# Attention and gated MLP: thirteen attention blocks beside the weight jobs instead of eleven, the last quantising pass by token halves, a reordered first stage

**Trace summary.** The page is one execution under the profiler, slowest core; times in us unless marked ns, Lnnn a source line. Parts: engine busy times, 40 slices in busy tenths (PEclk is TensorE's granted clock), DMA queues, the critical chain, the costliest instruction groups (busy, mean ns, idle before and its releaser), DMA issues.

```text
span 2029.1 us, 27833 instructions; the slowest of 8 cores (2010.5 to 2029.1 us)
## 1 busy us (share of the span) xinstructions
PE 1868.8 (92%) x8960; PEld 674.8 (33%) x8960; DVE 1221.9 (60%) x1533; ACT 1488.0 (73%) x1669; POOL 229.6 (11%) x317
## 2 busy tenths in 40 slices
PE   4999999889999999999997777789999988899998
PEld 2544333333333333333332111122222222234443
DVE  3874977576666566666646888867676644302223
ACT  6853444468788888888889999999999999950000
POOL 0000000001111111111101111112111111220000
PEclk9999999999999999999999999999999999999999
DMA  6973112464444644464426666779999799932231
GB/s 160 235 175 94 58 61 79 143 205 131 145 125 127 198 142 143 130 178 141 132 88 207 244 214 213 265 238 283 318 316 321 237 276 269 294 96 81 99 117 68
DMA packets 169167, 357.13 MB, mean 176 GB/s; under 512 B 51012, under 2 KB 75588, under 8 KB 166980
## 3 DMA queue, kind: packets, MB, share of 16 engines
q1 hardware_dynamic: 150132, 300.56, 45.8%
q0 software_dynamic: 18896, 54.81, 10.4%
HBM read 208.24 MB, written 146.93 MB: 175 GB/s over the span
## 4 chain that ended last, share of the span: by engine, by line
PE 58%; DMA 19%; ACT 16%; DVE 5%; issue 1%; SPq 0%; DVEq 0%; ACTq 0%; POOLq 0%
PE P L638 15%; ACT pt L820 13%; DMA t_scr<-gtmp 10%; PE P L589 8%; PE P L710 8%; PE P L689 6%; PE P L655 6%; DMA gin<-t_scr 5%; PE P L567 4%; PE P L691 4%; PE P L727 3%; ACT gtmp L828 2%; DVE gtmp L1147 2%; PE P L632 2%; PE P L610 1%
## 5 line engine op out<-in xcount | busy, mean ns | idle before, releaser
L820 ACT ACTIVATE pt<-P,scbc 128x1024 bf16<-128x1024 f32 x1024 | 1076.3, 1292 | 8.3 <-PE P L657 8.3
L655 PE MATMUL P<-ktq 64*128 64x512 bf16 x1024 | 387.5, 379 | 104.2 <-ACT pt L820 58.5
L689 PE MATMUL P<-pt,vpair 128*128 128x512 bf16 x1024 | 400.4, 391 | 9.0 <-DVE ev L1074 8.5
L657 PE MATMUL P<-ktq 64*128 64x512 bf16 x1024 | 396.7, 388 | 0.0
L691 PE MATMUL P<-pt,vpair 128*128 128x512 bf16 x1024 | 389.8, 381 | 0.0
L638 PE MATMUL P<-x_q,wT 128*128 128x512 bf16 x1536 | 366.2, 382 | 1.6 <-ACT eb L799 1.1
L655 PEld LDWEIGHTS P<-ktq 64*128 64x128 bf16 x1024 | 94.5, 92 | 545.7 <-issue 539.0
L1043 DVE TENSOR_REDUCE amx<-eb 128x1 f32<-128x512 f32 x192 | 129.7, 682 | 211.0 <-ACT eb L799 211.0
L799 ACT ACTIVATE eb<-P 128x512 f32<-128x512 f32 x192 | 114.6, 597 | 146.3 <-PE P L638 132.9
L638 PEld LDWEIGHTS P<-x_q,wT 128*128 128x128 bf16 x1536 | 150.6, 99 | 186.6 <-issue 10.9
L689 PEld LDWEIGHTS P<-pt,vpair 128*128 128x128 bf16 x1024 | 98.1, 96 | 241.8 <-issue 241.1
(11 more groups left out here) (107 smaller groups left out, 1926.9 us busy)
## 6 DMA issues: line engine op xcount, KB each, us to landing
gin<-t_scr SPq DMA_DIRECT2D x96, 512.0 KB, 9.8
up_scr<-eb SPq DMA_DIRECT2D x96, 256.0 KB, 3.2
gate_scr<-eb SPq DMA_DIRECT2D x96, 256.0 KB, 2.8
gin<-gate_scr SPq DMA_DIRECT2D x48, 512.0 KB, 4.6
t_scr<-gout SPq DMA_DIRECT2D x48, 512.0 KB, 3.0
gout<-up_scr SPq DMA_DIRECT2D x48, 512.0 KB, 12.1
t_scr<-gtmp SPq DMA_DIRECT2D x48, 512.0 KB, 9.2
v_scr<-vst SPq DMA_DIRECT2D x32, 384.0 KB, 5.2
```

Of the source, the lines that this page charges most:

```text
L655: pe.matmul(sc[:, 0:QB], b[0:64, j * 128:(j + 1) * 128], b[0:64, q0:q0 + QB], start=True, stop=True, tile_position=(0, 0))
L657: pe.matmul(sc[:, QB:2 * QB], b[64:128, j * 128:(j + 1) * 128], b[64:128, q0:q0 + QB], start=True, stop=True, tile_position=(64, 0)).then_ ...
L689: pe.matmul(acc[:, 0:QB], vb[:, j, 0:128], pt[j % 4][:, 0:QB], start=(j == 0), stop=(j == NK - 1))
L820: act.activation(pt[j % 4], (P0, P1)[j % 2], AF.Exp, bias=scbc[:, 8 + pp:9 + pp], scale=0.125)._wait_ge(S_("score_pe"), g + 1) \
```

**Starting point.**

| stretch (us) | what runs | TensorE busy us | ScalarE busy us | VectorE busy us | DMA share |
|---|---|---|---|---|---|
| 0 to 20 | LayerNorm, first loads | 1.86 | 13.49 | 8.68 | 0.85 |
| 20 to 40 | first values | 10.02 | 11.82 | 3.64 | 0.44 |
| 60 to 100 | values | 40.00 | 30.68 | 31.35 | 0.96 |
| 400 to 410 | first jobs | 6.45 | 2.90 | 6.01 | 0.57 |
| 600 to 700 | attention beside jobs | 99.93 | 80.95 | 63.97 | 0.52 |
| 1100 to 1200 | attention, gate pass | 74.32 | 100.00 | 78.97 | 0.68 |
| 1500 to 1600 | attention, product pass | 92.47 | 100.00 | 71.18 | 0.98 |
| 1600 to 1700 | attention, output pass | 89.92 | 96.21 | 49.23 | 0.84 |
| 1800 to 1900 | down and output projection | 99.72 | 8.59 | 23.48 | 0.34 |

**Computes.**

```python
xn = layernorm(x)                                  # x: (4, 4096, 1024)
q, k, v = heads(xn @ Wq.T + bq), heads(xn @ Wk.T + bk), heads(xn @ Wv.T + bv)   # 16 heads of 64
q, k = rope(q, k)
s = merge(softmax(q @ k.T / 8) @ v) @ Wo.T + bo

xq   = act_qdq(xn)                                 # 16-bit quantise, one scale for the whole tensor
up   = act_qdq(xq @ lpbq_dequant(w_up).T)          # 4-bit weights in blocks of 32; inner size 3072
gate = act_qdq(xq @ lpbq_dequant(w_gate).T)
gate = act_qdq(gate * fixed_qdq_u16(sigmoid(gate)))
o    = act_qdq(gate * up)
y = x + s * silu(o @ lpbq_dequant(w_down).T)
```

**Change tried.**

- `MIX` goes from 11 to 13: the same 247 jobs are spread over 416 steps instead of 352. The three passes start two blocks later: gate with 9 tiles a block instead of 8, product at the same 6, output at the same 12, now ending in the last block, with two tiles behind the attention.
- The output pass goes through its tiles by halves of the tokens. When 24 tiles are stored, SyncE loads the first token group, two blocks before the attention ends; the output weights and the second group are loaded when it has ended.
- The copy of a block's output out of PSUM is written at the head of the next block's list, the reciprocal of the sums four tiles in instead of two.
- The first 15 jobs use the four banks of P0 and P1 instead of the two of P3, and wait for less. The first dequantisations come four units earlier. Nine stores of results are issued ahead of the second pair's load, and the softmax bound is computed after result 7 instead of 2.
- In the first stage the identity has a semaphore of its own, the value weights come in quarters after row tile 0, VectorE makes the plain sums of the first four tiles, the row sums go in other batches, and the copies of the transposed tiles follow the sums by 2 to 6 tiles instead of 6. One bias buffer serves `bv` and later `bo`.

```diff
-LNB = [(0, 1), (1, 2), (2, 4)] + [(i, i + 4) for i in range(4, NT, 4)]
+LNB = [(0, 2), (2, 4), (4, 6), (6, 8)] + [(i, i + 4) for i in range(8, NT, 4)]
-MIX = 11
+MIX = 13
+def lag(i):
+    return 2 if i < 4 else 3 if i < 10 else 4 if i < 16 else 5 if i < 22 else 6
...
-GATE = spread(MIX, [4, 8, 8, 8, 8, 8, 4])
-PROD = spread(MIX + 6, [2, 6, 6, 6, 6, 6, 6, 6, 4])
-OUT = spread(MIX + 14, [4, 12, 12, 12, 8])
+GATE = spread(MIX, [3, 9, 9, 9, 9, 9])
+PROD = spread(MIX + 6, [4, 6, 6, 6, 6, 6, 6, 6, 2])
+OUT = spread(MIX + 14, [6, 12, 12, 12, 4])
...
+    def job_bank(i):
+        at_ = (P0, P0, P1, P1)[i % 4] if i < JP else P3
+        return at_[:, (i % 2) * 512:(i % 2 + 1) * 512]
...
+    JP = J0 - 2
...
-        for i in range(4):
-            load_x(i)
-        for dst, src in ((ident, identc), (rotm, rotc), (sel[:, 0:30], selc), (bqk_sb, bqk),
-                         (bv_bc, bv.broadcast_to((128, D))), (bo_bc, bo.broadcast_to((128, D)))):
+        load_x(0)
+        load_x(1)
+        sp.dma_start(ident, identc).then_inc(S_("ident_in"), 16)
+        load_x(2)
+        load_x(3)
+        for dst, src in ((bias_bc, bv.broadcast_to((128, D))), (rotm, rotc), (sel[:, 0:30], selc),
+                         (bqk_sb, bqk)):
...
-        store_gu(2)
-        store_gu(3)
+        for n in range(2, 8):
+            store_gu(n)
         sp.wait_ge(S_("bound_dve"), 5)
         sp.dma_start(red_scr[9:10, 0:8], scal[0:1, 56:64]).then_inc(S_("bound_out"), 16)
-        store_gu(4)
-        store_gu(5)
+        store_gu(8)
...
+        rows_o = lambda t: slice((t % NI) * 128, (t % NI + 1) * 128)
+        cols_o = lambda t: slice((t // NI) * PW, (t // NI + 1) * PW)
...
+                if t == NI + 4:
+                    for k in range(4):
+                        sp.wait_ge(S_(f"o_out{k}"), 16 * NI // 4)
+                    sp.wait_ge(S_("pv_done"), NBLK - NQ)
+                    load_group(0)
                 store_o(t)
...
+        sp.wait_ge(S_("pv_done"), NBLK)
+        sp.dma_start(wo_sb, woT.rearrange("(c p) e -> p c e", p=128)).then_inc(S_("wo_in"), 16)
         for k in range(4):
             sp.wait_ge(S_(f"o_out{k}"), 16 * NP // 4)
-        load_group(0)
-        sp.wait_ge(S_("pv_done"), NBLK - NQ)
-        sp.dma_start(wo_sb, woT.rearrange("(c p) e -> p c e", p=128)).then_inc(S_("wo_in"), 16)
+        load_group(1)
...
-        pool.wait_ge(S_("x_in3"), 16)
-        pool.dma_start(wvT, wqkvT[:, 2 * D:3 * D].rearrange("(c p) e -> p c e", p=128)) \
-            .then_inc(S_("wv_in"), 16)
+        pool.wait_ge(S_("x_in0"), 16)
+        for k in range(4):
+            pool.dma_start(wvT[:, 2 * k:2 * k + 2, :],
+                           wqkvT[k * 256:(k + 1) * 256, 2 * D:3 * D].rearrange("(c p) e -> p c e", p=128)) \
+                .then_inc(S_(f"wv_in{k}"), 16)
...
-            if u >= NU - 20 and u % 2 == 0:
-                q, k = divmod((u - NU + 20) // 2, 3)
+            if NU - 24 <= u < NU - 4 and u % 2 == 0:
+                q, k = divmod((u - NU + 24) // 2, 3)
...
-            if n == 2:
+            if n == 7:
                 dve.wait_ge(S_("bsum_in"), 16)
...
-        for ci in range(MIX, NBLK):
+        for ci in range(MIX, NBLK + 1):
...
-            for k in range(max(2, len(work))):
+            if ci == NBLK:
+                out_copy(NBLK - 1)
+            for k in range(max(4, len(work))):
+                if k == 0 and MIX < ci < NBLK:
+                    out_copy(ci - 1)
...
-                if k == 1 and ci > MIX:
+                if k == 3 and ci > MIX:
                     norm_rcp(ci - 1)
-            out_copy(ci)
-        norm_rcp(NBLK - 1)
```

More of the change, by code:

```diff
@@ L50, in spread @@
         t += n
-    assert t == NP
+    at_[NBLK] = range(t, NP)
     return at_
-GATE = spread(MIX, [4, 8, 8, 8, 8, 8, 4])
-PROD = spread(MIX + 6, [2, 6, 6, 6, 6, 6, 6, 6, 4])
-OUT = spread(MIX + 14, [4, 12, 12, 12, 8])
+GATE = spread(MIX, [3, 9, 9, 9, 9, 9])
+PROD = spread(MIX + 6, [4, 6, 6, 6, 6, 6, 6, 6, 2])
+OUT = spread(MIX + 14, [6, 12, 12, 12, 4])
 def build_core():
@@ L109, in build_core @@
     bqk_sb = sb("bqk_sb", [128, 16], F32)
-    bv_bc = sb("bv_bc", [128, D], BF16)
-    bo_bc = sb("bo_bc", [128, D], BF16)
+    bias_bc = sb("bias_bc", [128, D], BF16)
     stat = sb("stat", [128, 7 * NT], F32)
@@ L127, in build_core @@
     srow = [sb(f"srow{i}", [128, 8], F32) for i in range(2)]
-    Z0, Z1, Z2, Z3, Z4 = 65536, 32768, 49152, 32768, 22528
+    Z0, Z1, Z2, Z3, Z4 = 65536, 32768, 49152, 34816, 22528
     ZT = Z0 + Z1 + Z2 + Z3 + Z4
@@ L159, in build_core @@
     eb = [at(f"eb{i}", [128, 512], F32, o3 + i * 2048) for i in range(6)]
-    wT = [at(f"wT{i}", [128, ND, 128], BF16, o3 + 26624 + i * 2048) for i in range(3)]
+    wT = [at(f"wT{i}", [128, ND, 128], BF16, o3 + 28672 + i * 2048) for i in range(3)]
     rbc_m = [at(f"rbc_m{i}", [128, QB], F32, o3 + 12288 + i * 2048) for i in range(2)]
@@ L179, in build_core @@
     obf = [at(f"obf{i}", [128, PW], BF16, o3 + 16384 + i * 2048) for i in range(4)]
[L180 to L183, removed]
+    ogr = [at("ogr0", [128, NI, 512], BF16, o0), at("ogr1", [128, NI, 512], BF16, o3)]
+    wo_sb = at("wo_sb", [128, ND, D], BF16, o0 + 24576)
+    s_sb = [at(f"s_sb{i}", [128, D], BF16, o0 + 40960 + i * 2048) for i in range(2)]
+    xres = [at(f"xres{i}", [128, D], BF16, o0 + 45056 + i * 2048) for i in range(2)]
     gsl = [at(f"gsl{i}", [128, D], F32, o0 + 49152 + i * 4096) for i in range(2)]
@@ L303, in sp_program @@
                 store_v(i - 2)
+        sp.dma_start(bias_bc, bo.broadcast_to((128, D))).then_inc(S_("bo_in"), 16)
         for u in range(NU):
@@ L351, in sp_program @@
         load_pair(1)
-        for n in range(6, 4 * NUG):
+        for n in range(9, 4 * NUG):
             i = job_no["A", n]
@@ L392, in load_t2 @@
                 sp.wait_ge(S_("o_quant"), 2 * (t - 3))
-            sp.dma_start(gin[t % 4], t2_scr[rows(t), cols(t)]).then_inc(S_(f"t2_in{t % 4}"), 16)
+            sp.dma_start(gin[t % 4], t2_scr[rows_o(t), cols_o(t)]).then_inc(S_(f"t2_in{t % 4}"), 16)
         def store_o(t):
             sp.wait_ge(S_("o_quant"), 2 * (t + 1))
-            sp.dma_start(o_scr[rows(t), cols(t)], obf[t % 4]).then_inc(S_(f"o_out{t % 4}"), 16)
+            sp.dma_start(o_scr[rows_o(t), cols_o(t)], obf[t % 4]).then_inc(S_(f"o_out{t % 4}"), 16)
         def load_group(tg):
@@ L408, in sp_program @@
             load_gate(t)
-        for ci in range(MIX, NBLK):
-            if ci % NQ == 0 and ci // NQ + 1 < PAIRS:
-                sp.wait_ge(S_("pv_done"), ci)
+        for ci in range(MIX, NBLK + 1):
+            if ci > MIX and ci % NQ == 1 and ci // NQ + 1 < PAIRS:
+                sp.wait_ge(S_("pv_done"), ci - 1)
                 load_pair(ci // NQ + 1)
@@ L436, in sp_program @@
                     load_t2(t + 4)
+        sp.wait_ge(S_("pv_done"), NBLK)
+        sp.dma_start(wo_sb, woT.rearrange("(c p) e -> p c e", p=128)).then_inc(S_("wo_in"), 16)
         for k in range(4):
             sp.wait_ge(S_(f"o_out{k}"), 16 * NP // 4)
-        load_group(0)
-        sp.wait_ge(S_("pv_done"), NBLK - NQ)
-        sp.dma_start(wo_sb, woT.rearrange("(c p) e -> p c e", p=128)).then_inc(S_("wo_in"), 16)
+        load_group(1)
         for i in range(2):
             sp.dma_start(xres[i], xb[i * 128:(i + 1) * 128, :]).then_inc(S_(f"xres_in{i}"), 16)
-        sp.wait_ge(S_("pv_done"), NBLK)
-        load_group(1)
         for i in range(NM):
@@ L461, in pool_program @@
     def pool_program():
-        pool.wait_ge(S_("x_in3"), 16)
-        pool.dma_start(wvT, wqkvT[:, 2 * D:3 * D].rearrange("(c p) e -> p c e", p=128)) \
-            .then_inc(S_("wv_in"), 16)
+        pool.wait_ge(S_("x_in0"), 16)
[3 more added lines that the diff above has]
+                .then_inc(S_(f"wv_in{k}"), 16)
         for k in range(12):
-            pool.wait_ge(S_("xn_made"), 4 + 2 * k)
+            pool.wait_ge(S_("xn_made"), 6 + 2 * k)
             if k < 8:
@@ L544, in pe_program @@
     def pe_program():
-        pe.wait_ge(S_("consts_in"), 96)
+        pe.wait_ge(S_("ident_in"), 16)
         def x_transpose(i):
@@ L559, in values @@
             pv = (P0, P1)[i % 2]
-            if i == 0:
-                pe.wait_ge(S_("wv_in"), 16)
             if i >= 2:
@@ L565, in values @@
             for c in range(ND):
+                if i == 0 and c % 2 == 0:
+                    pe.wait_ge(S_(f"wv_in{c // 2}"), 16)
                 for f in range(2):
@@ L614, in pe_program @@
         pe.wait_ge(S_("wqk_in"), 16 * 8)
+        pe.wait_ge(S_("consts_in"), 64)
         for u in range(NU + 1):
@@ L625, in job @@
             kind, n = jobs[i]
-            bank = P3[:, (i % 2) * 512:(i % 2 + 1) * 512]
-            if i >= 2:
+            bank = job_bank(i)
+            if i in (0, 2):
+                pe.wait_ge(S_("kb_made"), 2 * NU - 2 + i)
+            elif i in (JP, JP + 1):
+                pe.wait_ge(S_("rope_sin"), NU)
+            elif i < JP and i >= 4:
+                pe.wait_ge(S_("job_copied"), i - 3)
```

(74 more changed lines are left out.)

**Forecast.** Three limits: TensorE full beside the jobs, ScalarE full afterwards, TensorE waiting for loads in the first stage. From 2029 us, less 11, 9 and 10, plus 3 for new waits, it forecast 2002 us, range 1988 to 2020.

**Effect.** New time over old: 1.0031, so close to no change.

Sixteen runs of the changed kernel have a median of 2033.99 us, sixteen of the kernel before 2029.6 us. The ratio is 1.0031, with a 95% interval of 1.0021 to 1.004: a little slower, where 2002 us was forecast. The profiled execution took 2031.53 us, and its slowest core, core 2, has a span of 2030.5 us; the fastest core ended at 2002.7 us, 8 us ahead of the fastest before (2010.5 us).

A forecast was written before the change was run, and what follows sets the result against it.

The forecast's parts named there:

- 11 for the jobs: Attention steps beside jobs: 64 more steps at 0.825 us instead of 1.007 us, 12 us won, less about 1 us.
- 9 for the first stage: First stage: 9 us won of TensorE's 23.5 us of waits for the last constant (13.5) and value weights (10.0).
- 10 for the lead-in: Lead-in of the jobs: nine result blocks stored before the second pair's load, four banks for first jobs; about 10 us won.
- 3 for new waits: Last passes: 3 us lost to new waits, with VectorE close to full and the output pass running to attention's end.
- loading the first token group early lets the down projection start as before: End of attention: token halves let the 3 MB load start early, so the down projection is not delayed.
- denser last passes: Gate at 9 tiles a block instead of 8, output pass until attention ends beside a 3 MB load; 3 us charged.
- The rival way named in the forecast: Output pass holds up block copies some 10 us in each last four blocks, delaying down projection: about 2040 us; no separate chance.
- 0.825 us: Attention step beside jobs: 500 us less 242 us of weight jobs and 32 us of transposes, over 274 steps.
- The forecast had 1 us for this: Block ends in the mixed stage: about 1 us lost at two more block ends with one output bank.
- the forecast's store of 18.1 us: Lead-in of the jobs: a result block's store takes 18.12 us on the chain, beside the second pair's load.

**Why the prediction was wrong.**

The forecast was 2002 us, from 2029 less 11 for the jobs, 9 for the first stage, 10 for the lead-in, plus 3 for new waits. The kernel took 2033.99 us against 2029.6 us, 0.3% more.

- **Main cause: the passes no longer fit beside the attention.** From the last job the three quantising passes need 666 to 688 us (674 to 692 us before); the attention that runs beside them needs 732 us on the slowest core with 11 job blocks and 662 us with 13. The last output tile came 41 us ahead of the last exponential before the change, and 26 us behind it after. The in-order lists then held the end: VectorE began the copies of the last two blocks 10 and 20 us after the attention's last matmul, behind tiles that waited for loads, and the stretch from the last exponential to the first output projection grew from 22.7 to 39.3 us. With the output pass's loads left out, and all else as changed, that stretch was 22.7 us again on the slowest core and the kernel took 2020 us, 0.7% less than the one before. So even with the end mended the gain is some 15 us, not the 27 us of the forecast: the terms for the jobs, the first stage and the lead-in were too large as well.
- **The early group load has a share in it.** The forecast said that loading the first token group early lets the down projection start as before. The load stood in the same SyncE list as the output tiles: the next tile came 12 to 15 us after the one before it on every core, and by an estimate from these tiles the pass lost 10 us. The passes' end moved by 67 us against the attention's on the slowest core, so most of that is not the load's. With the jobs beside 11 blocks the early load cost 15 us (2050.7 against 2042.9 us); at 13 it was not measured alone.
- **The step that failed** was the charge of 3 us for "denser last passes", which cost 16.6 us behind the attention on the slowest core, and the sentence that the down projection would start as before. Tiles per block and busy shares were compared, but never the length of the passes with the length of the attention left. Both could be read before: the last output tile came at 1758 us and the last exponential at 1799 us, 41 us of slack, and the change takes 64 steps of 1.007 us, 64 us, from the attention that is left when the passes start. The rival way named in the forecast (copies held up by some 10 us in each of the last four blocks by an output pass that waits for its loads, and a late down projection, 2040 us) came true in its second half, and its time was nearer: the copies of blocks 27 to 30 did come 26 to 44 us late on the slowest core, but TensorE waited at most 1.5 us for one inside the attention; the down projection waited 11.4 us.
- **The jobs: 11 us forecast, between 1 us won and 2 us lost on quiet cores.** An attention step beside jobs costs 0.86 us, not 0.825 us: the starts of the score matmuls are 0.86 us apart in steps without a job. The subtraction took the transposes at their busy time of 32 us, of which only some 24 us are the steps' own (53 transpose jobs, each adding 0.45 us between the starts of score matmuls). That is 2 us of the 64 steps. Another 6.4 us went at the heads of six blocks, where TensorE waited for the copy out of the one output bank and before the change never did: with jobs spread thinner, fewer of them stand ahead of a block's first output matmuls to hide it. The forecast had 1 us for this. Counted from the first exponential, 11 blocks took 642.2 to 643.7 us on the four cores that lost little in block 0, and 13 take 707.3 to 708.7 us on the same cores: 63.6 to 66.5 us more, where two blocks of pure attention take 64.4 us.
- **The first stage: 9 us forecast, 5.3 us found.** The wait of 13.5 us for the constants went and 5.6 of the 10.0 us for the weights, but the waits for normalised tiles rose from 1.1 to 16.9 us, 10.7 us of them for the first tile. So TensorE traded waits for the DMA for waits for LayerNorm.
- **The lead-in: 10 us forecast, about 4 us found on the slowest core.** Up to the first exponential nothing was won: from the last key projection to it took 41.8 us before and 43.1 us after. The bound is now computed after result 7, whose buffer waits for a store beside the first pair's load, so a store of 15.1 us stands on the chain there. What was won lies in block 0, where the forecast's store of 18.1 us (409.1 to 427.2 us) had held up the attention: before, block 0 took 63.8 us on the slowest core and 58.1 us on the two cores without that wait; after, with fewer jobs in it, it takes 54.2 to 55.4 us on all. So the wait in it fell from 5.7 us to about 1 us. With the bound computed after result 2 the four cores that were late there won about 4 us ahead of the first exponential, but no gain in time is shown (ratio 1.002, interval 0.9997 to 1.0044), and one core read was again late behind the attention.
- **Not forecast: 8 us of stalls in blocks 28 to 30 went.** Before, those blocks took 36.3, 33.7 and 34.9 us on the slowest core where others take 32.2 us; after, all take 32.2 us. Five of the eight cores had no such stall before. This gain, too, was given back behind the attention.
- **What is left open.** With the jobs back beside 11 blocks and the rest as changed the kernel took 1.1% more than before, and 0.4% more when the first token group was loaded after the pass. So the early group load costs 0.75% there. The rest fits a tanh of the last gate block that comes 12 us later there than before, by the changed spacing; it was not tried alone, and it does not arise with 13 blocks. How the 16.6 us at the end divide between the two blocks less and the early load was not measured.

**What to carry to other kernels.**

When work runs beside a longer stage, compare the length of the whole side chain, from what starts it to its last store, with what is left of the main stage after the change; a busy share of 49% on VectorE beside the output pass says nothing, since a chain of loads, not the engine, sets that length. A bulk load put early into the list of such a chain takes its time from the chain. A later start of such a chain costs nothing until its slack is used up, and then every in-order list that it shares (copies, weight loads, residual loads) is late with it, so relieving one list only shows the next.

**What the runs showed of the hardware that was not expected.**

- Tiny transfers were slow in a full DMA. The store of 16 sums to HBM (0.1 KB) took 14.0 us beside the first pair's load after the change and 11.8 us before; the hops of a block's softmax sums through HBM took 3 to 9 us each near the end. VectorE stands in `norm_rcp` for them: one such wait was 18.3 us.
- Cores with the same program differ by 28 us (2002.7 to 2030.5 us) in one execution. The core that ended last has the lower granted clock (0.989 against 0.995) and the longer passes (688 against 666 us). With the pass's loads left out the difference is 13 us (2005.1 to 2018.1 us).
- A wait of TensorE had a price behind it as well. After the wait of 11.4 us the granted clock was 0.50 from 1797 to 1801 us, the lower of the two levels (1.2 GHz): the first ten matmuls of the down projection started 0.43 us apart and the later ones 0.22 us. The 96 matmuls ahead of the output projection took 22.9 us, 20.9 us before the change.
- Issuing a transfer was not always short. SyncE mostly took 0.3 to 0.4 us to issue a tile's load or store; in the full DMA the four transfers of the token group took 6.6 us to issue, one of them 4.5 us, and the store behind them 3.0 us.
